# A decoder layer with cross-attention exponentials by halves and self-attention scores over four PSUM banks

**Trace summary.** How to read it: one execution, slowest core, us unless ns; L and a number is a source line. 1 busy time by engine, 2 the same in 40 slices (tenths; PEclk the granted TensorE clock), 3 DMA queues, 4 the chain that set the end, 5 groups by cost and what they waited for, 6 DMA issues and landing times.

```text
span 792.1 us, 19759 instructions
## 1 busy us (share of the span) xinstructions
PE 702.8 (89%) x6833; PEld 628.6 (79%) x6833; DVE 511.8 (65%) x1547; ACT 435.5 (55%) x1279; POOL 259.4 (33%) x457
## 2 busy tenths in 40 slices
PE   5999999999999999999999999999999885399993
PEld 4888888888888888888888888888888774289993
DVE  3366767666766676667666766677666766447773
ACT  4666565555555655555565556555555652045551
POOL 2222222223222222322322223232322331238775
PEclk9999999999999999999999999999999997579997
DMA  8100000000000000000000000000000000357660
GB/s 226 41 7 14 6 14 6 17 10 18 10 17 10 17 10 17 10 17 10 17 11 17 11 16 11 17 10 11 17 10 11 18 9 0 94 173 194 188 186 17
DMA packets 34520, 29.96 MB, mean 38 GB/s; under 512 B 9594, under 2 KB 27882, under 8 KB 34425
## 3 DMA queue, kind: packets, MB, share of 16 engines
q1 hardware_dynamic: 26360, 13.96, 6.9%
q10 hardware_dynamic: 5760, 10.49, 4.4%
q0 software_dynamic: 2304, 4.27, 1.6%
HBM read 23.28 MB, written 5.93 MB: 37 GB/s over the span
## 4 chain that ended last, share of the span: by engine, by line
PE 62%; ACT 15%; DVE 15%; issue 5%; DMA 1%; POOL 1%; SPq 0%; POOLq 0%; ACTq 0%; DVEq 0%
ACT logits L590 10%; PE ps L1001 9%; PE ps L1079 8%; PE ps L1089 7%; PE ps L1040 7%; PE ps L1070 6%; PE ps L1240 5%; PE ps L1230 5%; PE ps L1110 4%; DVE lowest L704 3%; DVE logits L696 3%; PE ps L1124 2%; ACT v L568 2%; ACT attnT L600 1%; DVE kept_rows L783 1%
## 5 line engine op out<-in xcount | busy, mean ns | idle before, releaser
L590 ACT ACTIVATE logits<-logits,lowest 128x77 f32<-128x77 f32 x256 | 89.4, 353 | 181.7 <-DVE lowest L704 181.7
L1070 PEld LDWEIGHTS ps<-v,probs 128*128 128x128 f32 x1024 | 121.1, 192 | 5.8 <-DVE attn L689 2.0
L1070 PE MATMUL ps<-v,probs 128*128 128x65 f32 x1024 | 121.6, 272 | 1.4 <-DVE attn L689 1.1
L539 ACT ACTIVATE probs<-ps 128x512 f32<-128x512 f32 x128 | 69.5, 595 | 54.0 <-PE ps L1001 54.0
L387 POOL TENSOR_SCALAR_AFFINE_SELECT probs<-probs 128x512 f32<-128x512 f32 x128 | 81.2, 658 | 52.5 <-ACT probs L545 52.4
L484 POOL COPY xrec<-xrec 128x128 f32<-128x128 f32 x32 | 9.1, 285 | 260.2 <-DVE xrec L723 260.2
L1040 PE MATMUL ps<-x_hi,w_hi 128*128 128x256 f32 x256 | 80.6, 315 | 8.8 <-DVE w_lo L893 8.1
L1079 PE MATMUL ps<-wout_sb,attnT 128*128 128x128 f32 x512 | 67.1, 285 | 18.9 <-ACT attnT L600 18.9
L1079 PEld LDWEIGHTS ps<-wout_sb,attnT 128*128 128x128 f32 x512 | 61.0, 195 | 28.2 <-ACT attnT L600 28.1
L1001 PE MATMUL ps<-qT,kT 64*128 64x128 f32 x1024 | 74.4, 285 | 0.3
L545 ACT ACTIVATE probs<-probs 128x512 f32<-128x512 f32 x128 | 73.8, 633 | 0.0
(11 more groups left out here) (162 smaller groups left out, 1561.1 us busy)
## 6 DMA issues: line engine op xcount, KB each, us to landing
w<-in_W ACTq DMA_DIRECT2D x40, 256.0 KB, 2.8
trow<-scratch SPq DMA_DIRECT2D x40, 66.0 KB, 2.4
xT_sb<-in_xT SPq DMA_DIRECT2D x16, 128.0 KB, 2.2
x_sb<-in_x SPq DMA_DIRECT2D x32, 64.0 KB, 1.8
w_sb<-in_W SPq DMA_DIRECT2D x4, 512.0 KB, 6.1
wqkv_sb<-in_w_qkv SPq DMA_DIRECT2D x3, 512.0 KB, 5.7
ctx_sb<-in_ctxT SPq DMA_DIRECT2D x32, 38.5 KB, 1.8
scratch<-nobody_row SPq DMA_DIRECT2D x8, 132.0 KB
```

The lines of the kernel that those rows point to most:

```text
L539: nc.scalar.activation(probs[g][:], ps[:, g % 2, :].rearrange("p (h i) -> p h i", h=4), ACT.Tanh, scale=1.0 / (DH ** 0.5 * SOFTCAP)).then_ ...
L590: last = nc.scalar.activation(logits[:, h, :], logits[:, h, :], ACT.Exp, bias=lowest[:, h:h + 1], scale=-1.0, accum_out=xsum[:, h:h + 1])
L1070: last = mm(ps[:, w, k * HEAD_W:(k + 1) * HEAD_W], probs[g][:, k, :], v1[u][:, head_of(g, k), :], start=True, stop=True)
```

**Timings so far.**

| what | value |
|---|---|
| median of 3 runs | 794.98 us |
| profiled execution: its own time, its span | 793.84 us, 792.1 us |
| TensorE matmul (PE) busy | 702.8 us (89%) |
| TensorE weight load (PEld) busy | 628.6 us (79%) |
| VectorE (DVE) busy | 511.8 us (65%) |
| ScalarE (ACT) busy | 435.5 us (55%) |
| GpSimd (POOL) busy | 259.4 us (33%) |
| PE, DVE, ACT busy from 400 to 500 us | 93.31, 67.59, 59.40 us |
| granted TensorE clock from 25 to 600 us | 1.00 |

**Computes.**

```python
x = layernorm(x + self_attn(x))              # 16 heads of 64, causal, gated
x = layernorm(x + cross_attn(ctx, x))        # 16 heads of 8, 77 keys, masked
x = layernorm(x + moe(x))                    # 8 experts, top 1, 128 -> 512 -> 128

# self_attn
sim  = 50 * tanh((q * 64**-0.5) @ k.T / 50)  # q, k, v = x @ w_qkv
attn = softmax(where(causal, -max, sim))
out  = (attn @ v * sigmoid(x @ w_gates)) @ w_out

# cross_attn
logits = (x @ wq + bq) @ (ctx @ wk + bk).T / sqrt(8) + mask * -1e9
out    = softmax(logits) @ (ctx @ wv + bv) @ wo + bo
```

**Change tried.** The cross-attention's exponentials are done in two halves of eight heads, each one instruction on shifted logits, where the first half was eight instructions with a bias and an accumulated sum each; VectorE shifts and sums both halves. The four score banks of a batch are made in one go in banks 0 to 3, and the q/k projections 0 and 1 go to banks 0 and 1. ScalarE does four tanh and then four exponentials; its copy of the first half of v comes ahead of the cross-attention's exponential. The transpose of xrec8 goes to bank 5 and ahead of the cross-attention's value product, and VectorE copies x1T after it has made xattnT. The waits follow the new use of the banks.

```diff
@@ -536,7 +536,7 @@
-                    nc.scalar.activation(probs[g][:], ps[:, g % 2, :].rearrange("p (h i) -> p h i", h=4), ACT.Tanh,
+                    nc.scalar.activation(probs[g][:], ps[:, g, :].rearrange("p (h i) -> p h i", h=4), ACT.Tanh,
                                          scale=1.0 / (DH ** 0.5 * SOFTCAP)).then_inc(tanh_done, 1)
@@ -553,13 +553,13 @@
                     capped(1)
+                    capped(2)
+                    capped(3)
                     exped(0)
                     exped(1)
-                    upper_next_x()
-                    capped(2)
-                    capped(3)
                     exped(2)
                     exped(3)
+                    upper_next_x()
@@ -580,20 +580,16 @@
+                def exped_x(half):
+                    heads = slice(8 * half, 8 * half + 8)
+                    act.wait_ge(shifted, 2 * m + half + 1)
+                    nc.scalar.activation(logits[:, heads, :], logits[:, heads, :], ACT.Exp, scale=-1.0).then_inc(
+                        xexp_done, 1)
+                keep_v(0)
                 if has(n, 1, B):
-                    at_least(act, lowest_done, m + 1)
-                    for h in range(H // 2):
-                        if h == 3:
-                            keep_v(0)
-                        if h == 6:
-                            keep_qk(3)
-                        last = nc.scalar.activation(logits[:, h, :], logits[:, h, :], ACT.Exp,
-                                                    bias=lowest[:, h:h + 1], scale=-1.0,
-                                                    accum_out=xsum[:, h:h + 1])
-                    last.then_inc(xexp_done, 1)
-                else:
-                    keep_v(0)
-                    keep_qk(3)
+                    exped_x(0)
+                keep_qk(3)
                 if has(n, 0, B - 1):
@@ -604,9 +600,7 @@
                 if has(n, 1, B):
-                    at_least(act, shifted, m + 1)
-                    nc.scalar.activation(logits[:, H // 2:H, :], logits[:, H // 2:H, :], ACT.Exp,
-                                         scale=-1.0).then_inc(xexp_done, 1)
+                    exped_x(1)
                     for g in range(2):
@@ -649,7 +643,7 @@
         def _(dve):
-            S, X, R, G = Chain(dve, dve_s, 5), Chain(dve, dve_x, 2), Chain(dve, dve_r, 1), Chain(dve, dve_g, 11)
+            S, X, R, G = Chain(dve, dve_s, 5), Chain(dve, dve_x, 4), Chain(dve, dve_r, 1), Chain(dve, dve_g, 11)
             T = Chain(dve, dve_t, 5 + 11)
@@ -668,7 +662,7 @@
                         dve.tensor_copy(dst[:, 2 * j:2 * j + 2, :],
-                                        ps[:, 2 + j, :].rearrange("p (c t) -> p c t", c=2)).then_inc(qk_kept, 1)
+                                        ps[:, j, :].rearrange("p (c t) -> p c t", c=2)).then_inc(qk_kept, 1)
@@ -701,24 +695,21 @@
                     dve.wait_ge(xscores_kept, 4 * m + 2 * half + 2)
-                    low = dve.tensor_reduce(lowest[:, heads], logits[:, heads, :], AX.X, ALU.min)
-                    if half == 0:
-                        low.then_inc(lowest_done, 1)
-                    else:
-                        X.mark(low)
-                def shift():
-                    heads = slice(H // 2, H)
+                    X.mark(dve.tensor_reduce(lowest[:, heads], logits[:, heads, :], AX.X, ALU.min))
+                def shift(half):
+                    heads = slice(8 * half, 8 * half + 8)
                     X.need()
...
+                def xsums(half):
+                    heads = slice(8 * half, 8 * half + 8)
+                    dve.wait_ge(xexp_done, 2 * m + half + 1)
+                    X.mark(dve.tensor_reduce(xsum[:, heads], logits[:, heads, :], AX.X, ALU.add))
                 def over_xsums():
-                    heads = slice(H // 2, H)
-                    dve.wait_ge(xexp_done, 2 * m + 2)
-                    X.mark(dve.tensor_reduce(xsum[:, heads], logits[:, heads, :], AX.X, ALU.add))
                     X.need()
@@ -739,16 +730,16 @@
+                if has_r:
+                    at_least(dve, xrecT_ready, r + 1)
+                    dve.tensor_copy(xrecT[:], ps[:, 5, P:2 * P]).then_inc(xrecT_kept, 1)
+                    dve.wait_ge(xrecT_kept, r + 1)
+                    at_least(dve, xav_ready, r + 1)
+                    dve.tensor_tensor(xattnT[:], ps[:, 7, 0:P], xrecT[:], ALU.mult).then_inc(xattnT_kept, 1)
                 if has_x:
...
                     dve.tensor_copy(x1T[:], ps[:, 4, 0:P]).then_inc(x1T_kept, 1)
-                if has_r:
-                    at_least(dve, xrecT_ready, r + 1)
-                    dve.tensor_copy(xrecT[:], ps[:, 4, P:2 * P]).then_inc(xrecT_kept, 1)
-                    dve.wait_ge(xrecT_kept, r + 1)
-                    at_least(dve, xav_ready, r + 1)
-                    dve.tensor_tensor(xattnT[:], ps[:, 7, 0:P], xrecT[:], ALU.mult).then_inc(xattnT_kept, 1)
@@ -787,6 +778,7 @@
                     minimum(0)
+                    shift(0)
                     masked(2)
@@ -797,6 +789,7 @@
                     minimum(1)
+                    shift(1)
@@ -814,7 +807,7 @@
                 if has_x:
-                    shift()
+                    xsums(0)
                 if r in GROUP_OF:
@@ -827,6 +820,7 @@
                 if has_x:
+                    xsums(1)
                     over_xsums()
@@ -992,13 +986,14 @@
                     else:
-                        at_least(pe, tanh_done, 4 * n + 2)
+                        at_least(pe, xpT_kept, 2 * (n - 1))
+                        at_least(pe, gates_kept, n + 1)
                     for k in range(4):
...
                             at = slice(u * P, (u + 1) * P)
-                            last = mm(ps[:, w, k * P:(k + 1) * P], kT[v // 2][rows, h // 2, at],
+                            last = mm(ps[:, g + w, k * P:(k + 1) * P], kT[v // 2][rows, h // 2, at],
                                       qT[v // 2][rows, h // 2, at],
@@ -1017,17 +1012,16 @@
                         return
-                    bank = (2, 3, 6, 6)[j]
+                    bank = (0, 1, 6, 6)[j]
                     if j == 0:
...
                             pe.wait_ge(w_lo_done, 1 + u)
-                        if isinstance(n, int) and n < 3:
+                        if n < 0:
                             at_least(pe, qk_kept, 2 * (n + 2))
-                        at_least(pe, xpT_kept, 2 * (n - 2) + 1)
+                        at_least(pe, tanh_done, 4 * n + 1)
                     elif j == 1:
-                        at_least(pe, gates_kept, n + 1)
-                        at_least(pe, xpT_kept, 2 * (n - 2) + 2)
+                        at_least(pe, tanh_done, 4 * n + 2)
                     elif j == 2:
@@ -1060,6 +1054,7 @@
                         at_least(pe, tanh_done, 4 * n + 4)
+                        at_least(pe, qk_kept, 2 * min(n + 3, B))
                         at_least(pe, v_kept, 2 * (n + 1))
@@ -1091,6 +1086,7 @@
                     scores(0)
+                    scores(2)
                 if has_r:
@@ -1098,8 +1094,10 @@
                 project_qk(1)
-                if has_s:
-                    scores(2)
+                if has_r:
+                    at_least(pe, xpT_b_kept, 2 * (r + 1))
+                    at_least(pe, xrec_spread, r + 1)
+                    tr(ps[:, 5, P:2 * P], xrec8[:], ident[:]).then_inc(xrecT_ready, 1)
                 if has_r:
@@ -1110,10 +1108,6 @@
                     last.then_inc(xav_ready, 1)
-                if has_r:
-                    at_least(pe, xpT_b_kept, 2 * r + 1)
-                    at_least(pe, xrec_spread, r + 1)
-                    tr(ps[:, 4, P:2 * P], xrec8[:], ident[:]).then_inc(xrecT_ready, 1)
                 if has_x:
@@ -1137,15 +1131,13 @@
                     if has_x:
-                        if has_qk and g < 2:
-                            at_least(pe, qk_kept, 2 * (n + 2) + g + 1)
-                        elif g == 3:
+                        if g == 3:
                             at_least(pe, y2_kept, n - 1)
...
                             at_least(pe, xpT_kept, 2 * (n - 2) + 1)
+                            at_least(pe, x2T_kept, n - 2)
                         elif g == 1:
                             at_least(pe, xpT_kept, 2 * (n - 2) + 2)
-                            at_least(pe, gates_kept, min(n + 1, B))
                         rows = slice(32 * g, 32 * g + 32)
@@ -1164,8 +1156,6 @@
                         at_least(pe, xscores_kept, 4 * m + 2)
-                    else:
-                        at_least(pe, qk_kept, 2 * (n + 2) + 2)
                     if isinstance(n, int) and n < 0:
```

More of the change, by code:

```diff
@@ L274, in decoder_layer @@
         xscores_ready, xscores_kept = sem("xscores_ready"), sem("xscores_kept")
-        lowest_done, shifted, xexp_done = sem("lowest_done"), sem("shifted"), sem("xexp_done")
+        shifted, xexp_done = sem("shifted"), sem("xexp_done")
         xrec_done, xrec_spread = sem("xrec_done"), sem("xrec_spread")
```

**Forecast.** The prediction took TensorE to bound the kernel where the change acts. Waits down 0.38 us a batch, 12 us over 31 batches, less 5 us for group-closing batches and routing, made net 7 us: 788 us, range 779 to 799.

**Effect.** New time over old: 1.0046, so close to no change.

The median of 20 executions is 798.89 us (791.51 to 802.38) against 793.86 us before (20 executions, 791.72 to 796.90); the ratio is 1.0046, 95% interval 1.0029 to 1.0063. The kernel became a little slower, not 7 us faster. Its times fall into two bunches, with nothing between them: ten of 791.5 to 797.6 us, where the mean granted TensorE clock is 0.961 to 0.968, and ten of 800.2 to 802.4 us, where it is 0.953 to 0.957. The median of the lower ten is 793.9 us, that of the upper ten 801.3 us, and 798.89 us lies in the gap between them. The kernel before has one bunch. The profiled execution, 793.58 us with a span of 791.8 us, is from the lower bunch, so its trace shows what the change does while the clock holds (up to batch 28), and a second trace was needed for the rest.

The account below looks back on a forecast made before the run.

Parts of the forecast that it names:

- the price of a wait: On TensorE: attention transposes wait 0.9 us for attn each batch, router's matmuls some 0.7 us for x2T in group-closing batches.
- The steady sum: Over 31 batches: waits fall 0.38 us each, 12 us; eight group-closing batches and routing give 5 us back; net 7 us.
- The mechanism of the halves: TensorE's waits on the v and attnT copies go; VectorE's shift(0), 0.79 us, delays normalise(1) and the x2T copy.
- The list of waits: TensorE's waits from 200 to 600 us before: attnT 12.4, v 10.4, xattnT 3.7 us; 26.5 us over 20 batches.
- Four score banks in a row and q/k in banks 0 and 1 should cost nothing: Score and q/k matmuls on TensorE: no cost, since the tanh of bank 0 ends before TensorE returns.
- the wait on xattnT: TensorE's third wait, 3.7 us over 20 batches, should be hidden by the earlier xrecT transpose.
- The prediction's rival: VectorE's 1.6 us more per batch delays q/k copies and x1T; TensorE waits over 1.5 us; 801 us; slower 0.16.

**Why the prediction was wrong.**

The forecast was a gain of 7 us, and the median came out 5 us above that of before. The 7 us were there in the middle of the kernel, but both ends took them back (see the last two points), so that with the clock at its best the changed kernel took 793.9 us, just as before. What made it slower than before is the clock.

**The main cause of the slower median: TensorE's clock falls behind the new waits.** The change gives TensorE a wait of 0.99 us (for attn) in every batch and one of 0.64 us (for x2T) right behind it in a batch that closes a group. In 17 of 30 executions the changed kernel took 800 us or more instead of 791.5 to 797.6 us. A trace of such an execution shows the waits of the faster ones to 0.01 us. Behind the pair of them it shows a granted clock of 0.87 over two group-closing batches, 25.5 us each instead of 22.3 us, and 23.9 us for a third: 8.1 us in all. In batch 1, behind a wait of 1.89 us that is also new, it shows 5.3 us more. Its start and its batches 29 to 31 were 4 us shorter, which leaves the 9.8 us between the two traces. With two matmuls of no use put into the 0.64 us gap, and nothing moved, no execution of ten reached 798 us, and the median was 790.85 us. With the x2T copy moved ahead of the shift, so that the gap goes, it was 789.37 us, with no second bunch; here each of the seven group-closing batches is also 0.9 us shorter by itself. The Trainium skill, page "TensorE: Matmul & The Clock Gate", section "Part 1: The HAM clock gate", has the level set by recent activity, and notes that the watch on it runs free of the program, so that one kernel's start varies from run to run. Two bunches of one and the same kernel fit that rule, but no run here shows the watch itself. The step that failed is the price of a wait: the prediction charged each new wait its own length and nothing for the clock, which the trace before had at 1.00. It even named both waits, and didn't ask what they do next to each other. Why the clock falls in some group-closing batches and executions and not in others stays open.

**The steady sum was right by luck, through errors that cancel.** It said that waits fall by 0.38 us a batch and that eight group-closing batches (there are seven) give back 5 us, net 7 us. Batches 2 to 28 took 539.4 us instead of 546.4 us at full clock, 7.0 us less. The mechanism of the halves came as told: the waits for ScalarE's copies of v and attnT vanished, VectorE's later scaling of attn made a wait of 1.0 us (forecast 0.9), the later x2T one of 0.64 us (forecast 0.7). But with the halves alone an ordinary batch gained 0.28 us, not 0.38 us, and a group-closing one lost 1.24 us, not 0.3 us: in those batches the kernel before had no attnT wait to win back, since the router's matmuls filled that time. The list of waits had said so: 15 waits on attnT in 20 batches. Alone, the halves cost 0.4 us a cycle of four at full clock, and with the clock falling and longer ends the kernel took 813.35 us. What made up for it is the next point.

**"Four score banks in a row and q/k in banks 0 and 1 should cost nothing" missed a gain.** Done without the halves they gave 790.49 us, 3.4 us faster than before, and 1.3 us a cycle of four, in spite of the late x_hi copy, which was in that kernel too. From their first start to the next matmul the 32 score matmuls of a batch take 1.99 us in one row and 2.18 us in two rows of 16. In even batches the wait on xattnT goes as well, which the prediction had counted: the matmuls behind it start 0.11 us after the last projection's instead of 0.48 us. These two make most of the 0.66 us that an even batch gained.

**x_hi was not looked at, and of the edits that were undone alone it is the dearest.** ScalarE's copy of the next inputs, x_hi, moved behind four tanh and four exponentials, and VectorE needs it ahead of xattnT, for which TensorE waits. It made odd batches 0.56 us longer and batch 1 0.9 us, 8.2 us by the traces, which the prediction put at nothing; with it put back alone the kernel took 785.95 us, below the forecast of 788 us. So the steady gain would have been 14 us without it, twice the forecast. No run has both this copy and that of x2T put right. The prediction's rival, that VectorE's 1.6 us more work a batch delays its later copies, holds TensorE up over 1.5 us a batch and gives 801 us, came near the number but not by its mechanism: the copies were late, but by a wait on ScalarE, and by 0.56 us in every other batch.

**The ends were left out.** The sum multiplied one steady batch by 31. Batch 1 took 1.5 us more, 0.9 us of it for x_hi, and batches 29 to 31 4.9 us more (3.1 us in the trace where more of it ran at full clock). Without projections TensorE waits 2.46 us for attn in batch 31 instead of 1.63 us: 0.8 us more, the length of the shift that now stands ahead of it on VectorE, with nothing won beside it.

**What to carry to other kernels.**

A wait on a TensorE that is busy over 90% of the time can have two prices, its length and the risk that the matmuls behind it run at half clock. In this kernel the place to look was two short waits close to each other, and filler work in the second, or one small copy moved ahead, took most of the second price away. A steady batch read from the trace stands for its own kind only: batches with an extra stage may lack the very wait that a change removes, and the first and last ones have none of the work that hides it. When a long row of work on one engine is reordered, follow everything that moved with it, small copies too, to the engine that needs it next. And where a kernel's times have two bunches, one trace tells half of the story, and the median may lie where no execution does.

**What the runs showed of the hardware.**

Waits of 0.99 and 0.64 us, 1.1 us of matmuls apart, in a TensorE that the windows from 100 to 600 us show busy 93 to 94 us of 100, stand right ahead of each fall of its granted clock from 2.4 to 1.2 GHz in the middle of the kernel, in some batches and executions and not in others: the same row of 16 matmuls took 1.95 us or 3.62 us. Filling 0.45 us of them raised the best mean clock of an execution from 0.968 to 0.971, and none of ten executions was above 798 us. The kernel before, with waits of 0.48 and 0.83 us in a batch, kept 1.00 from 25 to 600 us. So did the changed kernel without the x2T gap, in the one trace taken, with waits of 0.98 us alone. VectorE's subtraction for x_lo, 128x256 elements, took 0.67 us in the changed kernel and 0.41 us with x_hi copied earlier; which neighbour slows it, no run here tells.
